# Layers 3 and 4 of a four-layer graph network: node windows read from a table, weights ordered by ScalarE

**Profile.** The page is one execution under the profiler, slowest core; times in us unless marked ns, Lnnn a source line. Parts: engine busy times, 40 slices in busy tenths (PEclk is TensorE's granted clock), DMA queues, the critical chain, the costliest instruction groups (busy, mean ns, idle before and its releaser), DMA issues. The chain is left out here.

```text
span 6348.8 us, 64840 instructions
## 1 busy us (share of the span) xinstructions
PE 3449.5 (54%) x14332; PEld 2213.2 (35%) x14332; DVE 3683.7 (58%) x7613; ACT 2010.3 (32%) x3008; POOL 2199.8 (35%) x2086
## 2 busy tenths in 40 slices
PE   5666599999999988852333333500024233333455
PEld 3555444444444434531223333400023222222343
DVE  6999899999999981011333222411156444455576
ACT  5999788878878770000000000000000000000000
POOL 0000033333333330016656666167712434451200
PEclk8999899999999998975555555555555555555556
DMA  2555544444444439651114211021100111110011
GB/s 81 162 163 163 159 111 118 115 112 120 108 116 113 113 88 210 140 118 37 40 38 87 46 44 44 12 32 35 27 11 20 25 26 24 25 27 15 2 27 39
DMA packets 546239, 474.72 MB, mean 75 GB/s; under 512 B 185725, under 2 KB 439688, under 8 KB 545037
## 3 DMA queue, kind: packets, MB, share of 16 engines
q1 hardware_dynamic: 493675, 416.13, 25.9%
q0 software_dynamic: 52288, 55.34, 4.3%
HBM read 351.39 MB, written 119.84 MB: 74 GB/s over the span
## 5 line engine op out<-in xcount | busy, mean ns | idle before, releaser
L819 PE MATMUL l_sum_ps<-arena,sums 125*65 125x500 f32 (+1 forms) x2600 | 1139.4, 576 | 9.9 <-ACT arena L780 4.8
L1707 POOL DMA_INDIRECT l_rows<-table,tile_src x782 | 766.5, 980 | 818.5 <-PE l_sum_ps L1880 567.2
L1880 PE MATMUL l_sum_ps<-l_rows,l_hot 128*128 x1962 | 525.0, 433 | 899.0 <-DVE l_hot L1800 572.2
L1135 POOL DMA_INDIRECT l_rows<-hidden_rows,tile_src x782 | 781.6, 1000 | 399.8 <-issue 227.7
L698 POOL COPY arena<-arena 125x750 f32<-125x750 f32 (+1 forms) x400 | 541.7, 1358 | 891.5 <-PE l_count_ps L808 857.4
L1196 PE MATMUL l_sum_ps<-l_rows,l_hot 128*125 x1612 | 421.5, 421 | 776.0 <-issue 699.1
L717 DVE SCALAR_TENSOR_TENSOR arena<-arena,far_past 125x750 f32<-125x750 f32 (+1 forms) x800 | 803.0, 1044 | 16.7 <-DMA arena<-score_rows 16.7
L764 ACT ACTIVATE arena<-arena,far_left 125x750 f32<-125x750 f32 (+1 forms) x800 | 713.3, 939 | 282.8 <-DVE arena L717 282.8
L1880 PEld LDWEIGHTS l_sum_ps<-l_rows,l_hot 128*128 128x128 f32 x1962 | 459.4, 321 | 964.5 <-issue 946.5
L728 DVE SCALAR_TENSOR_TENSOR arena<-arena,l_count_ps 125x750 f32<-125x750 f32 (+1 forms) x800 | 735.2, 960 | 97.3 <-ACT arena L769 48.8
L1800 DVE SCALAR_TENSOR_TENSOR l_hot<-window_iota,rel,l_att 128x128 f32<-128x128 f32 x981 | 332.5, 352 | 594.4 <-issue 578.9
(11 more groups left out here) (445 smaller groups left out, 3073.0 us busy)
## 6 DMA issues: line engine op xcount, KB each, us to landing
arena<-counts SPq DMA_DIRECT2D x300, 328.1 KB
counts<-arena SPq DMA_DIRECT2D x324, 284.4 KB
arena<-counts SPq DMA_DIRECT2D x21, 2843.8 KB
arena<-counts SPq DMA_DIRECT2D x100, 382.8 KB
l_attr<-edge_attr_in SPq DMA_DIRECT2D x97, 256.0 KB
arena<-score_rows SPq DMA_DIRECT2D x24, 732.4 KB
l_rows<-hidden_rows,tile_src POOLq DMA_INDIRECT x782
l_rows<-table,tile_src POOLq DMA_INDIRECT x782
```

Of the source, the lines that this page charges most:

```text
L819: last = nc.tensor.matmul(sum_ps[0:F + 1, c, 0:hi - lo], h_one[:, w, :], z[k % ZS][:, lo:hi], start=(w == 0), stop=(w == W - 1))
L1135: pool.indirect_dma_start(rows[:, b % RING, t, :], None, m.hidden_rows[:, :], bass.IndirectOffsetOnAxis(ap=m.tile_src[:, k:k + 1], axis=0) ...
L1707: pool.indirect_dma_start(rows[:, t % RING3, :], None, m.table3[:, :], bass.IndirectOffsetOnAxis(ap=m.tile_src[:, t:t + 1], axis=0)).then_ ...
L1880: last = nc.tensor.matmul(sum_ps[g % 4][:, i * (F + 1):(i + 1) * (F + 1)], hot[g % 3][:, i, :, :].rearrange("p h j -> p (h j)"), rows[:, b ...
```

**Starting point.**

- time, median of 3: 6300.61 us (6286.37 to 6303.27)
- profiled execution: 6350.57 us, span 6348.8 us
- VectorE busy: 3683.7 us (58%), 7613 instructions
- TensorE busy: 3449.5 us (54%), 14332
- GpSimd busy: 2199.8 us (35%), 2086
- ScalarE busy: 2010.3 us (32%), 3008

**Reference program.**

```python
# layer 3: sum of products by destination
msg = h[src] * e                                   # e: 100000 x 64
summed = segment_sum(msg, dst, n_nodes)
h_N = summed / maximum(cnt, 1.0)[:, None]
x = x + concatenate([h, h_N], 1) @ W.T + b

# layer 4: attention with 8 heads, every node has a loop to itself
e = leaky_relu(a_src[src] + a_dst[dst], 0.2)
e = exp(e - segment_max(e, dst)[dst])
alpha = e / segment_sum(e, dst)[dst]
out = segment_sum(alpha[:, :, None] * h[src], dst)  # 8 heads x 64
x = x + ...  # mean over heads, two layer norms, a small dense network
```

**Modification.**

- `Unpack.window` reads the windows themselves, four per load, from a table of four rows (partitions 0, 32, 64 and 96) in place of one packed word per 16 steps; `pack_windows` becomes four copies. This holds for layer 3 and layer 4.
- In layer 4 ScalarE copies the 8 weights of each step into `step_att`, ordered by steps and up to 16 groups ahead, and takes the register work for the place in the ring with it. VectorE then builds the one-hots of 4 steps by one multiplication, with the comparison against the node row made for 16 steps at once.
- In `prepare`, the eight scans by head in each of the two maxima become one over 1024 elements, with a gate of that length; the eight fused operations for the first and for the last group of a tile become two over all heads each.
- The 25 scatters of layer 4's node values move from its start to the end of the tables' stage, and two writes there are split in two.

```diff
@@ -62,7 +61,10 @@
 KJ = -(-STEPS3 // PACK) * PACK
 STEPS = 4
 GROUP = 4
+AHEAD = 16
+HERE = 16
 WEIGHTS = 4
+AT_LOAD = 4
 BLOCKS = [(0, 7), (7, 6), (13, 6), (19, 6)]
 WIDEST = 7
 PAIR = 2
...
@@ -166,18 +168,12 @@
         return [self.stack.enter_context(self.nc.semaphore(f"{self.tag}_{name}{i}")) for i in range(n)]
 
 
-def pack_windows(v, own, windows, moves, weights, words_f, words):
-
-
-    of_word = windows.rearrange("p (n i) -> p n i", i=PACK)
-    own(v.tensor_copy(moves[:, :, 0], of_word[:, :, 0]))
-    own(v.tensor_tensor(moves[:, :, 1:PACK], of_word[:, :, 1:PACK], of_word[:, :, 0:PACK - 1], ALU.subtract))
-    for i in range(PACK):
-        last = v.memset(weights[:, i:i + 1], float(2 ** (FIELD + i - 1) if i else 1))
-    own(last)
-    own(v.tensor_tensor(moves, moves, over(weights.unsqueeze(1), tuple(moves.shape)), ALU.mult))
-    own(v.tensor_reduce(words_f, moves, AX.X, ALU.add))
-    return v.tensor_copy(words, words_f)
+def keep_windows(v, windows, table):
+
+    each = table.shape[1]
+    for i in range(4):
+        last = v.tensor_copy(table[32 * i:32 * i + 1, :], windows[32 * i:32 * i + 1, i * each:(i + 1) * each])
+    return last
 
 
 class Unpack:
...
@@ -189,16 +185,13 @@
     def window(self, k):
         assert k == self.last + 1
         self.last = k
-        if k % PACK == 0:
-            _, values = self.nc.values_load_multi_w_load_instructions(
-                self.words[0:1, k // PACK:k // PACK + 1], engines=[self.kind], min_val=0, max_val=2 ** (FIELD + PACK - 1) - 1,
-                skip_runtime_bounds_check_because="pack_windows makes words of FIELD + PACK - 1 bits")
-            self.word = values[0]
-            self.now = self.engine.snap(self.word & (2 ** FIELD - 1)).with_bounds(min_val=0, max_val=self.count - 1)
-        else:
-            moved = (self.word >> (FIELD + k % PACK - 1)) & 1
-            self.now = self.engine.snap(self.now + moved).with_bounds(min_val=0, max_val=self.count - 1)
-        return self.now
+        each = self.words.shape[1]
+        row, i = 32 * (k // each), k % each
+        if i % AT_LOAD == 0:
+            _, self.values = self.nc.values_load_multi_w_load_instructions(
+                self.words[row:row + 1, i:i + AT_LOAD], engines=[self.kind], min_val=0, max_val=self.count - 1,
+                skip_runtime_bounds_check_because="the table holds windows, which are under count")
+        return self.values[i % AT_LOAD]
 
     def place(self, k, window, ring):
 
...
@@ -1056,8 +1047,7 @@
-        pack_windows(v, own, self.window_f[0:1, :], self.moves[:, :, :], self.weights[:, :], self.words_f[:, :],
-                     m.tile_words[:, :]).then_inc(self.to_pe, 1)
+        keep_windows(v, self.window_f, m.tile_words).then_inc(self.to_pe, 1)
 
     def pick_keys(self, pe):
         nc = self.nc
...
@@ -1583,13 +1571,22 @@
-            sp.dma_start(m.table3[0:N, :].rearrange("(w p) c -> p w c", p=P), rows[:, :, :]).then_inc(written, 16)
+            for lo, hi in ((0, WIDE), (WIDE, P)):
+                sp.dma_start(m.table3[0:N, :].rearrange("(w p) c -> p w c", p=P)[lo:hi, :, :], rows[lo:hi, :, :]).then_inc(written, 16)
             sp.wait_ge(values_ready, 1)
-            sp.dma_start(m.node_values[:, :].rearrange("(w p) c -> p w c", p=P), m.values3[:, :, :]).then_inc(written, 16)
+            for lo, hi in ((0, WIDE), (WIDE, P)):
+                sp.dma_start(m.node_values[:, :].rearrange("(w p) c -> p w c", p=P)[lo:hi, :, :], m.values3[lo:hi, :, :]).then_inc(written, 16)
             sp.dma_start(m.node_loop[:, :].rearrange("(w p) h -> p w h", p=BLK), loop[:, :, :]).then_inc(written, 16)
             sp.wait_ge(copied, chunks)
             sp.dma_start(m.turned3[:, :], h_turned[:, :]).then_inc(written, 16)
-            sp.wait_ge(written, 80)
+            sp.wait_ge(written, 112)
+
+        @block.gpsimd
+        def _(pool):
+            pool.wait_ge(values_ready, 1)
+            for w in range(W):
+                pool.indirect_dma_start(m.firsts[:, :], bass.IndirectOffsetOnAxis(ap=m.first_edge[:, w:w + 1], axis=0),
+                                        m.values3[:, w, :], None).then_inc(m.scattered, 16)
 
 
 def part_tiles(p):
...
@@ -1694,9 +1694,6 @@
         @block.gpsimd
         def _(pool):
             nc.gpsimd.memset(key_i[2][:, :], -1).then_inc(keys_blank, 1)
-            for w in range(W):
-                pool.indirect_dma_start(m.firsts[:, :], bass.IndirectOffsetOnAxis(ap=m.first_edge[:, w:w + 1], axis=0),
-                                        m.values3[:, w, :], None).then_inc(scattered, 16)
             for p in range(NP):
...
@@ -1725,15 +1722,16 @@
-                own(v.tensor_scalar(gate[N_, :], same[N_, :], -1.0, FAR, ALU.add, ALU.mult))
-                own(v.tensor_scalar(in_first[N_, :], key[N_, :], key[N_, 0:1], -FAR, ALU.not_equal, ALU.mult))
-                own(v.tensor_scalar(in_last[N_, :], key[N_, :], key[N_, TILE - 1:TILE], -FAR, ALU.not_equal, ALU.mult))
+                own(v.tensor_scalar(gate[N_, 0:H * TILE].rearrange("p (h e) -> p h e", h=H),
+                                    over(same[N_, :].unsqueeze(1), (n, H, TILE)), -1.0, FAR, ALU.add, ALU.mult))
                 dve.wait_ge(raw_in, 16 * (p + 1))
                 if p == 0:
                     dve.wait_ge(firsts_in, 16 * NP)
+                own(v.tensor_scalar(in_first[N_, :], key[N_, :], key[N_, 0:1], -FAR, ALU.not_equal, ALU.mult))
+                own(v.tensor_scalar(in_last[N_, :], key[N_, :], key[N_, TILE - 1:TILE], -FAR, ALU.not_equal, ALU.mult))
                 own(v.tensor_copy(raw[N_, 0, 0:H], tile_first[N_, p, 0:H]))
                 for h in range(H):
-                    last = v.tensor_tensor_scan(near[N_, h, :], same[N_, 0:TILE], raw[N_, :, h], 0.0, ALU.mult, ALU.add)
+                    last = v.tensor_tensor_scan(near[N_, h, :], same[N_, :], raw[N_, :, h], 0.0, ALU.mult, ALU.add)
                 own(last)
                 dve.wait_ge(far_ready, p + 1)
                 far = far_ps[N_, :, :].rearrange("p c (h e) -> p (c h) e", e=TILE)
...
@@ -1742,13 +1740,10 @@
-                for h in range(H):
-                    last = v.tensor_tensor_scan(top[N_, h, ::-1], gate[N_, 1:TILE + 1][:, ::-1], near[N_, h, ::-1], -FAR,
-                                                ALU.add, ALU.max)
-                own(last)
+                flat_top, flat_near = top[N_, :, :].rearrange("p h e -> p (h e)"), spare[N_, :]
+                own(v.tensor_tensor_scan(flat_near, gate[N_, 0:H * TILE], flat_top, -FAR, ALU.add, ALU.max))
+                own(v.tensor_tensor_scan(flat_top[:, ::-1], gate[N_, 1:H * TILE + 1][:, ::-1], flat_near[:, ::-1], -FAR,
+                                         ALU.add, ALU.max))
...
@@ -1781,13 +1776,12 @@
-                for h in range(H):
-                    last = v.scalar_tensor_tensor(top[N_, h, :], in_first[N_, :], first_last[N_, 0, h:h + 1], top[N_, h, :],
-                                                  ALU.add, ALU.max)
-                own(last)
-                for h in range(H):
-                    last = v.scalar_tensor_tensor(top[N_, h, :], in_last[N_, :], first_last[N_, 1, h:h + 1], top[N_, h, :],
-                                                  ALU.add, ALU.max)
+                for a, inside in enumerate((in_first, in_last)):
+                    own(v.tensor_tensor(near[N_, :, :], over(inside[N_, :].unsqueeze(1), (n, H, TILE)),
+                                        over(first_last[N_, a, :].unsqueeze(2), (n, H, TILE)), ALU.add))
+                    last = v.tensor_tensor(top[N_, :, :], near[N_, :, :], top[N_, :, :], ALU.max)
+                    if a == 0:
+                        own(last)
                 last.then_inc(top_ready, 1)
                 dve.wait_ge(top_ready, p + 1)
                 v.tensor_tensor(z[N_, :, :], z[N_, :, :], top[N_, :, :], ALU.subtract).then_inc(z_ready, 1)
...
@@ -1795,13 +1789,15 @@
             def build(g):
                 if g >= 3:
                     dve.wait_ge(sums_ready, g - 2)
-                for k in steps_of(g):
-                    windows[k] = unpack.window(k)
-                    last = v.scalar_tensor_tensor(
-                        hot[g % 3][:, k - STEPS * g, :, :], over(m.window_iota[:, :].unsqueeze(1), (TILE, H, J)), m.rel3[:, k:k + 1],
-                        over(att[:, bass.ds(unpack.place(k, windows[k], RING3), 1), :].rearrange("p a h -> p (a h)").unsqueeze(2), (TILE, H, J)),
-                        ALU.is_equal, ALU.mult)
-                last.then_inc(hot_ready, 1)
+                o, n = STEPS * g % HERE, len(steps_of(g))
+                if o == 0:
+                    ahead = min(HERE, KJ - STEPS * g)
+                    v.tensor_tensor(here[:, 0:ahead, :], over(m.rel3[:, STEPS * g:STEPS * g + ahead].unsqueeze(2), (TILE, ahead, J)),
+                                    over(m.window_iota[:, :].unsqueeze(1), (TILE, ahead, J)), ALU.is_equal).then_inc(here_ready, 1)
```

(60 more changed lines are left out.)

**Estimate beforehand.** Issue of register instructions, dear under gathers, and GpSimd were taken as the bounds of layers 3 and 4. 6300 - 80 - 230 - 30 - 20 = 5940 us, 8 times in 10 between 5730 and 6130.

**Effect.** The kernel now needs 5.1% less time.

The changed kernel takes 5975.56 us (median of 4 runs, 5955.53 to 5992.01) against 6298.6 us before: a ratio of 0.9489, 95% interval 0.9455 to 0.9522, 323 us less. The profiled execution has a span of 5990.2 us, against 6348.8.

What follows compares the result with a forecast made beforehand.

Steps and rivals of the forecast that it cites:

- the reasoning from issue: Layers 3 and 4: no engine is full; mostly issue of register instructions sets the pace, dear while GpSimd gathers.
- Layer 3, by the table: Layer 3: shift, mask and addition per step go, a load per four steps comes; 80 us given back.
- GpSimd's 172 us of waits: Layer 3: GpSimd waited 172 us for something other than its own issue; half, 80 us, was to come back.
- The sign for it: Layer 3: TensorE's idle time is nearly all issue, 699.1 of 776.0 us.
- The scatters that start earlier: Layer 4's scatters, 25 at 1.29 us, start earlier and give 30 us.
- Layer 4 from its first to its last gather: Layer 4 under gathers: 230 of GpSimd's 567.2 us of waits for sums given back; gathers not hidden fully.
- The step that failed: Layer 4 under gathers: a group of four steps falls from 22.4 us of VectorE to under 10.
- The rest of layer 4, after the last gather: Fewer operations in the parts and in the tail after layer 4's last gather: 20 us.
- The pace at rest: Layer 4 with GpSimd at rest: a group of four steps falls from 2.8 to about 2.3 us.
- The share of the table: Layer 3's 80 us rested on the table's fewer register instructions; layer 4's 230 us on VectorE's relief.
- The parts' wide operations: In prepare: the wide operations were taken to cost what the eight small ones did.
- The way to the other side: Layer 4: ScalarE's copies issue at 4.2 us and set the pace; loads slow layer 3's TensorE; about 6330 us; slower 0.05.

**Why the prediction was right, and where it was not.**

The main cause, outright: under GpSimd's gathers the two layers were paced by how fast instructions came out of the engines' queues, register instructions among them, and the change took instructions out. Reading the windows from a table, which changes no operation inside the two layers, alone gave a ratio of 0.9694 (193 of the 323 us). Moving VectorE's per-step register work to ScalarE, with one multiplication for the one-hots of four steps, alone gave 0.98 (126 us); the fewer operations per part alone gave 0.9994. Together that is 0.0512 of the time, and the whole change gives 0.0511 (5975.56 us against 6298.6); the scatters that moved, 24 us by the two traces, are in none of the three.

Not all of the second part is instructions that are never counted as busy. Where the queues weren't slow, in the groups of four steps that took up to 6 us, a group of layer 4 went from 3.31 to 2.38 us. Of these 0.93 us, 0.57 is VectorE's busy time (2.36 to 1.79 us), one operation of 0.69 us in place of four of 0.35, and 0.36 is gaps. By an estimate from these numbers, 0.57 us over some 185 groups, about 105 of the 323 us is operation time.

The terms below are read from the two traces, which lie 359 us apart, 36 more than the medians.

- The total. 5940 us was forecast, 5730 to 6130 as range, and 5975.56 came: the direction, the range and the reasoning from issue held. The terms did not all hold.
- Layer 3, by the table: 80 us forecast, 65 came. Half of GpSimd's 172 us of waits was taken to come back; 72 did, and its gathers took 1180.3 us before and 1124.1 after. The sign for it was TensorE's idle time, 776.0 us ahead of its matmuls, nearly all of it issue. That number is 776.0 us after the change too, while TensorE's busy time there fell from 421.5 to 361.4 us; ends of matmuls are modelled, so this split shows little. The trace's records of register instructions show more: from layer 3's first gather to its last sum those of 0.65 to 0.76 us fell from 406 to 17 on TensorE (285 to 12 us) and from 302 to none on VectorE (212 us).
- The scatters that start earlier: 30 us forecast, 24 came between layer 3's last sum and layer 4's first gather.
- Layer 4 from its first to its last gather: 230 us forecast, out of the 567.2 us that GpSimd waited for sums; 176 came. That wait did fall by 238 us, to 329.3, but GpSimd's other idle time grew by 32 and the gathers' busy time by 30. The step that failed is that a group of four steps under gathers would fall from 22.4 us to under 10. In the first, unbroken run of gathers it took 23.8 us before and 22.4 after. VectorE's 4.2 us per one-hot did go, but TensorE stood right behind it: the semaphore of its sums rose once per 22.4 us. With TensorE's register work for its slot taken out and all matmuls kept, the groups stayed at 22.4 us; with every second matmul left out, and the register work for its slot with it, they took 11.3. The slow groups, those over 6 us, did not get shorter (13.5 us before, 14.6 after), they got fewer, 42 for 53.
- The rest of layer 4, after the last gather: 20 us forecast, with the parts; 88 came. The term was mis-sized. After the last gather 77 groups of 3.73 us on average stood before, and 75 of 2.65 us after, which is the 88 us. The pace at rest had been put at 2.8 us going to 2.3, from one stretch without gaps; of the groups up to 6 us 61 took 2.8 us before, but 54 took 3.7. In all of layer 4 the groups up to 6 us gave 141 us (595 to 454), the largest single item of its 264.
- The share of the table. The sum gave the table layer 3 and VectorE's relief nearly all of layer 4. With the table alone layer 4 was 113 us shorter by its trace, beside layer 3's 55.
- The parts' wide operations were taken to cost what the small ones did: alone they moved nothing (0.9994).
- The way to the other side, ScalarE's copies issuing at 4.2 us each under gathers and setting the pace: they come 1.40 us apart, and 2.80 once per four, where a load stands, so 7.0 us per group. TensorE was three times as slow, so ScalarE did not set it.

The two misses in layer 4, 54 us too much and 68 us too little, nearly cancel; that the total came out closer than its terms is luck.

The operation that replaced four took 0.687 us for 128x512. The Trainium skill ("VectorE: DVE Perf Modes", the section on the TRN2 errata) gives (N + 151) / 0.96 ns for an fp32 add of two tensors with N elements per partition, by which this multiplication would take an estimated (512 + 151) / 0.96 = 691 ns. This case's trace agrees, with 687 ns.

**What to carry to other kernels.**

Count the instructions of each engine's queue, register instructions included, beside its busy time, above all on engines that work while GpSimd issues gathers; taking out instructions that are never counted as busy can be worth percents. When one engine is relieved, read what the next one delivered from its semaphore before crediting the whole wait: here the queues of VectorE, ScalarE and TensorE were slow at the same time. Where a long run of gathers goes on beside other work, try to break it: a wait for the landing of every fifth gather of layer 4 brought the ratio from 0.9489 to 0.9203, another 3%. From then on the gathers themselves set the pace, at 1.65 us each: in eleven of layer 4's 13 parts of up to 64 tiles VectorE stood idle for some 38 us until the part's rows were there.

**What the runs showed that was not expected.**

Gathers slow the other queues only once they have run on for a while, and the slowness outlives them shortly. In the kernel before, GpSimd issued one run of 16 gathers from 5239.2 to 5258.1 us; VectorE's gaps in front of its builds in that run:

```profile
5242.99 0.35 DVE L1800 SCALAR_TENSOR_TENSOR l_hot<-window_iota,rel,l_att 128x128 f32<-128x128 f32 x1 [0.18 <-issue]
...
5247.10 0.35 DVE L1800 SCALAR_TENSOR_TENSOR l_hot<-window_iota,rel,l_att 128x128 f32<-128x128 f32 x1 [0.52 <-issue]
5249.30 0.35 DVE L1800 SCALAR_TENSOR_TENSOR l_hot<-window_iota,rel,l_att 128x128 f32<-128x128 f32 x1 [1.85 <-issue]
...
5258.42 0.35 DVE L1800 SCALAR_TENSOR_TENSOR l_hot<-window_iota,rel,l_att 128x128 f32<-128x128 f32 x1 [4.60 <-issue]
5262.23 0.35 DVE L1800 SCALAR_TENSOR_TENSOR l_hot<-window_iota,rel,l_att 128x128 f32<-128x128 f32 x1 [3.45 <-issue]
5262.76 0.35 DVE L1800 SCALAR_TENSOR_TENSOR l_hot<-window_iota,rel,l_att 128x128 f32<-128x128 f32 x1 [0.18 <-issue]
```

The same delay, 7 to 8 us from the run's start, stands in the runs that begin at 5158.9, 5266.9 and 5294.3 us. In the slow stretch many of VectorE's and ScalarE's register instructions, of 0.05 to 0.23 us in the run's first 6 us, are recorded with 0.70 us each, and one step's matmul takes TensorE 5.6 us (22.4 us per group of four). With the changed kernel's gathers broken into runs of five the slowness is all but gone: 3 groups over 6 us for 42. What in a gather does this was not tried; the wait after every fifth shortens the runs, spaces the gathers and keeps fewer of them in flight, and no run tells these apart. The operations themselves stay as long as they are, ScalarE's copy 0.21 us in and out of it, so their own access to the on-chip memory is hardly what is slow; that is argued and not shown by a run. With it agrees the Trainium skill ("SBUF — State Buffer", the section on SBUF's two separate sides), by which TensorE's and ScalarE's ports never wait on another engine; no run here shows a port directly.
